# More FFN ring buffers, another order of quantising x and of the last attention steps, warming products gated by stages

### What is the reference?

```python
x = x + xattn(layernorm(x), ctx, ctx, Wq, bq, Wk, bk, Wv, bv, Wo, bo)   # x (8, 256, 256), ctx (8, 120, 256), 16 heads of 64
x = x + ffn(layernorm(x), clip_x, clip_down, w_gate, w_up, w_down)

def _act_fake_quant(x, clip_factor):
    scale = jax.nn.sigmoid(clip_factor) * jnp.max(jnp.abs(x)) / QMAX     # one maximum over the whole tensor
    return jnp.clip(_ste_round(x / scale), -QMAX - 1.0, QMAX) * scale

def ffn(x, clip_x, clip_down, w_gate, w_up, w_down):                     # inner width 704
    xq = _act_fake_quant(x, clip_x[0])
    gate = jnp.einsum('bsh,ih->bsi', xq, _weight_fake_quant(w_gate))
    up = jnp.einsum('bsh,ih->bsi', xq, _weight_fake_quant(w_up))
    h = _act_fake_quant(jax.nn.silu(gate) * up, clip_down[0])
    return jnp.einsum('bsi,hi->bsh', h, _weight_fake_quant(w_down))
```

### What does the change do?

The sil buffers become four and the up_sb buffers three. GpSimd starts on its part of x after the first two clips. The first piece of x that TensorE turned is copied back by VectorE instead of ScalarE. The warming products are split and gated by the semaphores of successive stages. The first half chunk of h is quantised in two tiles, one by VectorE and one by ScalarE. In the last attention steps the output slots, the transposes and VectorE's residues of them are in another order, and the clip scales are computed in step 31 instead of 28.

```diff
@@ -55,7 +55,8 @@
 UNITS = CH // 2 * IT
 UT = 2 * PT
 BY_VECTOR = (0, 2)
-WARM = (8, 12, 22, 4, 14, 5)
+WARM = (8, 12)
+SIL_RING, UP_RING = 4, 3
 HALF = SLOTS // 2
 
 
@@ -146,13 +147,13 @@
         ffn = ExitStack()
         peak = sb("peak", [P, 2], f32, ffn)
         peaks = sb("peaks", [P, UNITS], f32, ffn)
-        up_sb = sb("up_sb", [P, 2, UT], f32, ffn)
+        up_sb = sb("up_sb", [P, UP_RING, UT], f32, ffn)
         peak_row = sb("peak_row", [1, 4], f32, ffn)
         scales = sb("scales", [P, 4], f32, ffn)
         gscale = sb("gscale", [P, 2 * IT], f32, ffn)
         xq = sb("xq", [P, NT, DM], bf16, ffn)
         xqT = sb("xqT", [P, NT, KT, P], bf16, ffn)
-        sil = sb("sil", [P, 2, UT], f32, ffn)
+        sil = sb("sil", [P, SIL_RING, UT], f32, ffn)
         h = sb("h", [P, CH // 2, IT, UT], f32, ffn)
         hq = sb("hq", [P, CH // 2, IT, UT], bf16, ffn)
         y = sb("y", [P, NT, DM], f32, ffn)
@@ -285,7 +286,7 @@
         LOW_STEPS = {-1: ("Wq", 1), 0: ("Wv", 2), 1: ("Wq", 2), 2: ("Wv", 3), 3: ("Wq", 3)}
         WO_STEPS = {3: 0, 6: 1}
         WOLO_STEPS = {4: 0, 5: 1, 7: 2, 8: 3}
-        CLIP_STEP = 28
+        CLIP_STEP = 31
         STATS_STEPS = {-1: 1, 5: 2, 11: 3}
         LN1_STEPS = {0: (1, 0), 1: (1, 1), 7: (2, 0), 8: (2, 1), 13: (3, 0), 14: (3, 1)}
         X_STEPS = {1: 2, 6: 3}
@@ -342,6 +343,10 @@
         def n_dve(n):
 
             return n + 1 - n_pool(n)
+
+        def first_tile(tensor, t):
+
+            return tensor[:, 0, :, t * P:(t + 1) * P]
 
         def half_chunk(tensor, g):
 
@@ -588,7 +593,7 @@
                 nc.gpsimd.tensor_tensor(rstd[:, 2 * i:2 * i + 2], veps[:, 2 * i:2 * i + 2], minus_half[:, 0:2], ALU.pow).then_inc(pool_rstd, 1)
 
 
-            pool.wait_ge(scale_done, 1)
+            pool.wait_ge(xq_done, 2)
             for g in range(3, CH + 1):
                 xs = x_part(xh2, g)
                 nc.gpsimd.tensor_scalar(xs, xs, scales[:, 1:2], ROUND, ALU.mult, ALU.add).then_inc(xr_late, 1)
@@ -599,7 +604,7 @@
                 p = n_pool(n) - 1
                 pool.wait_ge(up_copied, p + 1)
                 pool.wait_ge(sil_done, n + 1)
-                nc.gpsimd.tensor_tensor(unit(h, n), up_sb[:, p % 2, :], sil[:, n % 2, :], ALU.mult).then_inc(h_pool, 1)
+                nc.gpsimd.tensor_tensor(unit(h, n), up_sb[:, p % UP_RING, :], sil[:, n % SIL_RING, :], ALU.mult).then_inc(h_pool, 1)
 
             for n in range(POOL_SUMS):
                 pool.wait_ge(y_done, n + 1)
@@ -744,27 +749,27 @@
             act.wait_ge(scale_done, 1)
             for g in range(3):
                 round_x(g)
-            transposed_x(0)
             transposed_x(1)
 
             act.wait_ge(gscale_done, 1)
             for n in range(UNITS):
                 act.wait_ge(gate_done, n + 1)
-                if n >= 2 and on_pool(n - 2):
-                    act.wait_ge(h_pool, n_pool(n - 2))
-                elif n >= 2:
-                    act.wait_ge(h_done, n_dve(n - 2))
-                nc.scalar.activation(sil[:, n % 2, :].rearrange("p (c t) -> p c t", c=2), gate_banks(n), ACT.Silu,
+                if n >= SIL_RING and on_pool(n - SIL_RING):
+                    act.wait_ge(h_pool, n_pool(n - SIL_RING))
+                elif n >= SIL_RING:
+                    act.wait_ge(h_done, n_dve(n - SIL_RING))
+                nc.scalar.activation(sil[:, n % SIL_RING, :].rearrange("p (c t) -> p c t", c=2), gate_banks(n), ACT.Silu,
                                      scale=gscale[:, n % IT:n % IT + 1]).then_inc(sil_done, 1)
                 if on_pool(n):
                     p = n_pool(n) - 1
                     act.wait_ge(up_done, n + 1)
-                    if p >= 2:
-                        act.wait_ge(h_pool, p - 1)
-                    nc.scalar.activation(up_sb[:, p % 2, :].rearrange("p (c t) -> p c t", c=2), up_banks(n), ACT.Copy,
+                    if p >= UP_RING:
+                        act.wait_ge(h_pool, p - UP_RING + 1)
+                    nc.scalar.activation(up_sb[:, p % UP_RING, :].rearrange("p (c t) -> p c t", c=2), up_banks(n), ACT.Copy,
                                          scale=gscale[:, IT + n % IT:IT + n % IT + 1]).then_inc(up_copied, 1)
 
             act.wait_ge(scale_done, 2)
+            nc.scalar.activation(first_tile(hq, 1).bitcast(i16), first_tile(h, 1), ACT.Copy, scale=scales[:, 3:4]).then_inc(hr_done, 1)
             for g in range(2 * CH):
                 if g not in BY_VECTOR:
                     nc.scalar.activation(half_chunk(hq, g).bitcast(i16), half_chunk(h, g), ACT.Copy, scale=scales[:, 3:4]).then_inc(hr_done, 1)
@@ -966,7 +971,7 @@
             def step(g):
 
                 transposed_weight(g - 1)
-                if g >= NSLOT - 1:
+                if g == NSLOT - 1:
                     transposed_outputs(g - 2)
                 if live(g + 1):
                     row_maxima(g + 1, 0)
@@ -975,7 +980,7 @@
                     keys_values(g + 2)
                 if live(g - 1):
                     divide(g - 1)
-                if live(g - 2) and g < NSLOT - 1:
+                if live(g - 2) and g != NSLOT - 1:
                     transposed_outputs(g - 2)
                 if live(g + 2):
                     queries(g + 2)
@@ -1039,11 +1044,17 @@
                     dve.wait_ge(xc_done, g - 2)
                     nc.vector.tensor_scalar(x_part(xq, g), x_part(xh2, g), ROUND, None, ALU.subtract).then_inc(xq_done, 1)
 
-            for g in range(3):
-                quantise_x(g)
-            dve.wait_ge(xqT_psum, 3)
-            nc.vector.tensor_copy(x_part(xqT, 2).rearrange("p t k c -> p k t c"),
-                                  xq_view(2).rearrange("p k (t c) -> p k t c", c=P)).then_inc(xqT_dve, 1)
+            def transposed_x(g):
+
+                dve.wait_ge(xqT_psum, g + 1)
+                nc.vector.tensor_copy(x_part(xqT, g).rearrange("p t k c -> p k t c"),
+                                      xq_view(g).rearrange("p k (t c) -> p k t c", c=P)).then_inc(xqT_dve, 1)
+
+            quantise_x(0)
+            quantise_x(1)
+            transposed_x(0)
+            quantise_x(2)
+            transposed_x(2)
             quantise_x(3)
             quantise_x(4)
 
@@ -1061,7 +1072,7 @@
                 dve.wait_ge(sil_done, n + 1)
                 nc.vector.scalar_tensor_tensor(out=unit(h, n).rearrange("p (c t) -> p c t", c=2), in0=up_banks(n),
                                                scalar=gscale[:, IT + n % IT:IT + n % IT + 1],
-                                               in1=sil[:, n % 2, :].rearrange("p (c t) -> p c t", c=2),
+                                               in1=sil[:, n % SIL_RING, :].rearrange("p (c t) -> p c t", c=2),
                                                op0=ALU.mult, op1=ALU.mult).then_inc(h_done, 1)
                 unit_peak(n - 1)
                 unit_peak(n)
@@ -1081,13 +1092,19 @@
                     ys = y[:, 2 * n:2 * n + 2, :]
                     nc.vector.tensor_tensor(ys, ys, x_sb[:, 2 * n:2 * n + 2, :], ALU.add).then_inc(res_late, 1)
 
-            for g in range(2 * CH):
-                if g in BY_VECTOR:
-                    nc.vector.tensor_scalar(half_chunk(hq, g).bitcast(i16), half_chunk(h, g), scales[:, 3:4], None,
-                                            ALU.mult).then_inc(hv_done, 1)
-                    dve.wait_ge(hv_done, BY_VECTOR.index(g) + 1)
-                else:
-                    dve.wait_ge(hr_done, len([i for i in range(g + 1) if i not in BY_VECTOR]))
+            def by_vector(dst, src, nth):
+
+                nc.vector.tensor_scalar(dst.bitcast(i16), src, scales[:, 3:4], None, ALU.mult).then_inc(hv_done, 1)
+                dve.wait_ge(hv_done, nth)
+
+            by_vector(first_tile(hq, 0), first_tile(h, 0), 1)
+            clipped(first_tile(hq, 0), h_first)
+            dve.wait_ge(hr_done, 1)
+            clipped(first_tile(hq, 1), hq_done)
+            by_vector(half_chunk(hq, 2), half_chunk(h, 2), 2)
+            for g in range(1, 2 * CH):
+                if g != 2:
+                    dve.wait_ge(hr_done, 2 if g == 1 else g)
                 clipped(half_chunk(hq, g), hq_done)
                 if g >= 2:
                     output(g - 2)
@@ -1286,32 +1303,36 @@
                     out_projection(m)
                 if live(g + 3):
                     keys_values(g + 3)
-                if g >= NSLOT - 1:
-                    last_out_slot(g - (NSLOT - 1))
+                if g == NSLOT:
+                    last_out_slot(0)
                 if live(g - 1):
                     transposed_outputs(g - 1)
                 transposed_weight(g)
 
             for g in STEPS:
                 step(g)
-            last_out_slot(HALF - 2)
-            last_out_slot(HALF - 1)
+            for i in range(1, HALF):
+                last_out_slot(i)
 
             for i in range(4):
                 pe.wait_ge(w_turned[i], 16)
 
             def spread_scale(which):
-                if which:
```

(40 more changed lines are left out.)

### What did one profiled run look like?

How to read it: one execution, slowest core, us unless ns; L and a number is a source line. 1 busy time by engine, 2 the same in 40 slices (tenths; PEclk the granted TensorE clock), 3 DMA queues, 4 the chain that set the end, 5 groups by cost and what they waited for, 6 DMA issues and landing times.

```text
span 286.7 us, 7843 instructions
## 1 busy us (share of the span) xinstructions
PE 258.9 (90%) x2984; PEld 188.8 (66%) x2986; DVE 233.6 (81%) x460; ACT 190.8 (67%) x513; POOL 204.1 (71%) x246
## 2 busy tenths in 40 slices
PE   4886999799999999999999999999999789996692
PEld 4644766567778888778887788888697334222381
DVE  4858898798877998888897998798966864878796
ACT  2367899758778677778767669878733067574660
POOL 2876999979977799997878688877581264554081
PEclk9889999999999999999999999999999969999799
DMA  7954467996968977797857694687772003000035
GB/s 233 350 185 88 99 146 144 155 201 146 156 144 120 181 140 135 154 113 148 112 77 104 66 127 77 75 121 103 150 113 54 0 15 59 3 1 0 0 112 183
DMA packets 95491, 32.90 MB, mean 115 GB/s; under 512 B 84613, under 2 KB 95198, under 8 KB 95454
## 3 DMA queue, kind: packets, MB, share of 16 engines
q1 hardware_dynamic: 95340, 32.39, 60.0%
q10 hardware_dynamic: 50, 0.01, 0.0%
q0 software_dynamic: 64, 0.00, 0.0%
HBM read 9.45 MB, written 2.10 MB: 40 GB/s over the span
## 4 chain that ended last, share of the span: by engine, by line
PE 63%; DVE 17%; POOL 10%; ACT 4%; DMA 3%; issue 2%; SPq 0%; POOLq 0%; DVEq 0%; ACTq 0%
PE high L1103 23%; PE low L1103 11%; PE pv L1103 7%; PE low L1162 6%; PE low L1215 4%; POOL prob L545 3%; PE low L1349 3%; PE low L1153 2%; PE pv L1349 2%; POOL prob L542 2%; DVE y L1076 2%; POOL h L602 2%; DMA probT<-prob 2%; DMA ctx_sb<-in_ctx 1%; DVE hq L1032 1%
## 5 line engine op out<-in xcount | busy, mean ns | idle before, releaser
L545 POOL TENSOR_TENSOR prob<-prob 128x480 f16<-128x480 f32 x64 | 70.7, 1105 | 5.3
L649 ACT ACTIVATE prob<-low,exp_bias 128x120 f32<-128x120 f32 x256 | 71.3, 361 | 2.2 <-ACT exp_bias L643 0.2
L542 POOL TENSOR_SCALAR prob<-prob 128x480 f16<-128x480 f32 x64 | 39.8, 622 | 25.5 <-ACT prob L649 24.7
L838 DVE TENSOR_REDUCE low<-low 128x4 f32<-128x480 f32 x64 | 39.1, 657 | 12.6 <-PE low L1162 12.3
L1103 PE MATMUL high<-xT,Wq_hi 128*128 128x512 f16 x128 | 38.9, 386 | 0.1
L1103 PE MATMUL pv<-v_hi,probT 120*128 120x65 f16 x512 | 28.9, 193 | 1.5 <-DMA probT<-prob 1.5
L1103 PEld LDWEIGHTS pv<-v_hi,probT 120*128 120x128 f16 x512 | 26.7, 97 | 5.2 <-DMA probT<-prob 1.6
L1103 PE MATMUL low<-Wo_hi,oT_hi 128*128 128x256 f16 x108 | 29.5, 273 | 0.0
L1103 PE MATMUL low<-Wo_hi,oT_lo 128*128 128x256 f16 x108 | 29.4, 272 | 0.0
L1103 PE MATMUL low<-Wo_lo,oT_hi 128*128 128x256 f16 x108 | 29.4, 272 | 0.0
L664 ACT ACTIVATE k_hi<-high,bk_sb 128x240 f16<-128x240 f32 x32 | 14.8, 464 | 20.4 <-PE high L1103 20.3
(11 more groups left out here) (187 smaller groups left out, 712.0 us busy)
## 6 DMA issues: line engine op xcount, KB each, us to landing
x_sb<-in_x SPq DMA_DIRECT2D x4, 512.0 KB, 4.0
out<-y SPq DMA_DIRECT2D x8, 256.0 KB, 2.2
Wk_stage<-in_L_xattn_Wk SPq DMA_DIRECT2D x4, 256.0 KB, 5.7
Wv_stage<-in_L_xattn_Wv SPq DMA_DIRECT2D x4, 256.0 KB, 5.9
Wq_stage<-in_L_xattn_Wq SPq DMA_DIRECT2D x4, 256.0 KB, 6.1
Wo_f<-in_L_xattn_Wo SPq DMA_DIRECT2D x1, 1024.0 KB, 9.1
probT<-prob SPq DMA_TRANSPOSE x64, 3.1
ctx_sb<-in_ctx SPq DMA_DIRECT2D x4, 240.0 KB, 4.3
```

The source lines that it names most:

```text
L542: nc.gpsimd.tensor_scalar(prob16[:, ring, hd, 0, :, 0:SK], prob[:, ring, hd], 1.0, 0.0, ALU.mult, ALU.add).then_inc(split_hi[hd], 1)
L545: nc.gpsimd.tensor_tensor(prob16[:, ring, hd, 1, :, 0:SK], prob[:, ring, hd], prob16[:, ring, hd, 0, :, 0:SK], ALU.subtract).then_inc(spli ...
L649: last = nc.scalar.activation(prob[:, ring, hd, u], S_bank[hd][:, u * SK:(u + 1) * SK], ACT.Exp, bias=exp_bias[:, ring, hd, u:u + 1], scal ...
L838: nc.vector.tensor_reduce(S_bank[hd][:, 4 * SK:4 * SK + 4], S_bank[hd][:, 0:4 * SK].rearrange("p (u k) -> p u k", u=4), X, ALU.max).then_i ...
```

### How fast was the old version?

| | |
|---|---|
| median of 3 runs | 288.78 us (287.9 to 289.73) |
| profiled execution: time, span | 288.5 us, 286.7 us |
| mean granted clock of TensorE | 0.974 |
| busy: TensorE | 258.9 us, 90% |
| busy: VectorE | 233.6 us, 81% |
| busy: GpSimd | 204.1 us, 71% |
| busy: ScalarE | 190.8 us, 67% |
| first and last silu of the FFN start | 235.2 us, 261.1 us |
| last maximum of h ends | 266.1 us |

### What happened to the run time?

Faster: a run takes 2.7% less time than it did.

The changed kernel takes 280.64 us (median of 4 runs, 279.39 to 281.9) against 288.34 us of the kernel before in the same comparison (median of 4, 287.47 to 289.73). The ratio is 0.9729 with a 95% interval of 0.9669 to 0.9789: 7.7 us faster. The profiled execution took 281.9 us, the longest of its four, and has a span of 279.7 us with a mean granted clock of 0.991 (before: 286.7 us and 0.974).

The account below looks back on a forecast made before the run. The prediction took the FFN loop's buffer ring as the largest term, with VectorE the next limit. Savings of 4.2 + 1.3 + 0.6 + 0.6 + 0.9 = 7.6 us gave 281.0 us, between 278.8 and 284.5.

Parts of the forecast that it names:

- a ring: FFN loop: ScalarE's up copy, GpSimd's 2.37 us product and next silu wait in turn, 4.65 us per two units; more buffers end it.
- The loop: Twelve FFN units, first VectorE product to last maximum: six pairs of 3.7 us make 22.3 instead of 26.6, saving 4.2 us.
- The feared gaps: FFN loop: gaps between VectorE's product (1.28 us) and two maxima (2.35 us), counted into about 3.7 us a pair.
- The clock term: Ahead of the FFN loop, TensorE's clock at 0.58 from 230 to 236 us: warming products spread over waits give back 1.3 us.
- the other order of x: Before the FFN loop: other copy order and GpSimd starting behind two clips make the first product start about 0.6 us earlier.
- The tail: After the FFN loop, VectorE is the limit; a half-size first piece saves about 0.6 us.
- The attention term: End of attention: VectorE's last division no longer waits, last output slots fill TensorE, 0.7 us; moved clip scales 0.2; together 0.9.
- Moving the clip scales: Last attention steps: the moved clip scales save 0.2 us.
- The way to the other side: FFN loop: warming gaps leave the clock at 1.2 GHz for half, 31.8 us instead of 26.6, kernel 292 us; no separate chance.

### Why was the prediction right in its sum and wrong in two of its terms?

**The main cause was named and holds.** The forecast was that more silu and up buffers break a ring (ScalarE's copy of up, GpSimd's product, the next silu) that paced the FFN loop. The buffers alone, put into the kernel before, took it to 282.63 us (ratio 0.9775), 2.25 of the 2.71% that the whole change brings (the intervals, 0.9725 to 0.9825 and 0.9669 to 0.9789, overlap); the whole change without them stayed at 287.62 us (ratio 0.9938). From the first VectorE product to the maximum over all units the loop took 26.59 us before, 20.96 after, 21.14 with the buffers alone and 26.96 with everything but them. The idle time that gave it away, 1.52 us ahead of every second silu with GpSimd's product as its releaser, is gone. The Trainium skill, Perfetto Trace Analysis, section Optimization Strategy, says that the same gap repeating on the engine that should be saturated can mean that there aren't buffers enough. The trace agrees on the buffers, but the gap stood on ScalarE, which was busy for only 3.43 of the 6 us from 248 us on, less than TensorE (5.44) and VectorE (4.57).

**The loop was mis-sized: 4.2 us forecast, 5.6 measured.** The step was the new period of two units, taken as 3.7 us: VectorE's 1.28 and 2.35 us with gaps between them. It is 3.44 us. Without waits the records of VectorE overlap, so their durations (3.6 us) are more than the engine needs. The period is also that of TensorE's sixteen products of 0.216 us, so both engines are full and no run tells which of them binds alone. The feared gaps were only in the waiting loop. Six pairs at 3.44 us make 20.6 us, close to the 20.96 measured. There is a slip in the forecast's arithmetic as well: six pairs of 3.7 us make 22.2 and would have saved 4.4 us, where 22.3 and 4.2 were written.

**The clock term was right about the place, and the other order of x brought nothing.** The forecast gave 1.3 us to warming ahead of the loop and 0.6 us to another order of quantising and copying x; measured were 1.62 us for both. With the old order put back and the new warming kept, the stage took 8.74 instead of 8.76 us (one run). With the old warming and the new order it took 10.59 us, at a clock of 0.73 and 0.70 from 230 to 242 us. So the 1.62 us go with the clock. How much that is differs between executions: with the buffers alone, the same instructions as before took 9.31 us here instead of 10.38, at a clock of 0.82 and 0.90 from 230 to 242 us. The step that failed is that an earlier first piece starts the loop earlier: the gate product needs the third piece as well, which TensorE turned 3.41 us behind the scale in both orders.

**The tail: 0.6 us forecast, 0.84 measured, but the reason was half wrong.** The forecast put it down to the half-size first piece. Before, VectorE idled 0.59 us for the first down product, which came late at a clock of 0.72 around 266 to 272 us; after, it does not idle there:

```profile
272.26 0.75 DVE L1076 SCALAR_TENSOR_TENSOR y<-low,scales,wd_scale_all 128x512 f32<-128x512 f32 x1 [0.59 <-PE low L1361]
...
265.32 0.74 DVE L1087 SCALAR_TENSOR_TENSOR y<-low,scales,wd_scale_all 128x512 f32<-128x512 f32 x1
```

The first line is from before, the second from after. Before, the twelve products of the first half chunk began 1.87 us behind the second scale; at the 1.48 us that twelve took after the change they would have ended at 3.35 us, ahead of VectorE, which was free at 3.88. So the clock accounts for the 0.59 us, and about 0.84 - 0.59 = 0.25 us are left for the smaller piece, an estimate, as it was not tried alone. With the old warming in the changed kernel the tail took 16.30 us instead of 14.81, with the smaller piece still in it.

**The attention term failed: 0.9 us forecast, 0 to 0.4 there.** Step of the forecast: VectorE's last division starts earlier, and the last output slots fill TensorE. From the last maximum of the scores on, the stage took 14.60 us before and 14.63 after; with the old order put back into the changed kernel it took 14.89 us and the kernel 280.92 us, and with the buffers alone in the kernel before, the old order too, 14.91 us. That is 0 to 0.3 us for the order. The last transposes of the outputs did come earlier, 10.63 us behind that maximum instead of 11.45. But this had been paid for: one output slot was moved behind the last weighted values, which then waited 0.92 us for the DMA that turns the probabilities, and three slots of 1.31 us instead of two stood behind the transposes. The work had only changed places around a wait. Moving the clip scales gave 0.1 us at most, not 0.2: from the row maxima near 140 us to the last ones it took 67.27 us in both profiles with the scales in step 28 and 67.17 to 67.24 us in the six with them in step 31.

**Sum.** Too little for the loop (1.4 us), the clock (0.3) and the tail (0.2) and too much for attention (about 0.9) and the order of x (0.6) nearly cancel, so that 281.0 us stood beside 280.64. That the buffers would be most of it was insight; that the rest came so close was luck. The way to the other side, a clock at 1.2 GHz for half of the loop, didn't happen in any profile: even with the old warming, ahead of the same buffers, the clock was back at 1.00 by 242 us, and the loop lost 0.34 us.

**What stays open.** With the old warming products and all the rest of the change the kernel took 284.65 us (ratio 0.9853, 0.9794 to 0.9911), yet the buffers alone, with the same warming and the old orders, gave 0.9775 (0.9725 to 0.9825). The intervals overlap. The four executions of the first lay between 282.46 and 286.21 us, and the clock was lower in its profile than in that of the second. Whether the new orders make the dip deeper when the warming is the old one, or only the executions differ, the runs don't tell. So what the new warming is worth is not pinned down either: 1.24% by these ratios when the rest is there, while everything but the buffers, the warming included, brought 0.62% over the kernel before.

### What carries over to other kernels?

When a product on a slow engine frees a buffer that an earlier engine waits for, follow the ring: here the period of 4.65 us was the sum of its members (1.11, 2.37 and 1.12 us, and the short issue times between them), and one buffer more replaced that sum by the busiest engines' own time. One additional silu buffer (three instead of two, up buffers left at two) gave the same loop of 20.96 us as four and three, in one run. Take a full engine's period from the distances between starts where it already runs without waits, and ask of every step brought forward which other input its consumer still needs.

### What did the runs show of the hardware?

TensorE's clock fell after short idle times. Before the change TensorE stood idle for 1.06, 0.79, 0.69 and 0.67 us within some 5 us, with few products between, and the granted clock was 0.58 in the 6 us from 230 us on, a mixture that lies mostly at 1.2 GHz. After the change the idle times were 0.95, 0.36, 0.63 and 0.35 us with more products between them, and the clock stayed at 1.00, 2.4 GHz, from 230 to 242 us in all five profiles that had the new warming. From TensorE's timelines, two lines of before and one of after:

```profile
228.71 0.38 PE L1310 MATMUL high<-peak_row,ones 1*128 1x2 f32 x2 [0.79 <-DVE peak_row L1021]
233.16 1.98 PE L1349 MATMUL low<-xqT,wgT 128*128 128x512 bf16 x4
...
229.84 0.38 PE L1326 MATMUL high<-peak_row,ones 1*128 1x2 f32 x2 [0.36 <-DVE peak_row L1026]
```

Four products of 512 columns took 1.98 us at the lower level and 1.03 us at the upper one.

The length of one idle time did not decide it. With everything of the change but the buffers, TensorE idled 1.93 us ahead of the second maximum (that of h), and the clock stayed at 1.00 from 260 to 272 us; with the old warming in the changed kernel it idled 1.63 and then 0.79 us around the same maximum, and the clock was 0.79 and 0.64 in these two stretches. The first of them:

```profile
264.32 1.04 PE L1143 MATMUL low<-wgT,identb 128*128 128x512 bf16 x4 [1.93 <-DVE peaks L1067]
```

The depth of the dip is not a property of the code alone. In the 6 us from the first scale on, and in the 6 us after them, the granted clock was 0.65 and 0.78 in the kernel before and 0.74 and 0.98 with the buffers alone, though the two execute the same instructions from the scale to VectorE's first product, which took 10.38 and 9.31 us. With all of the change but the warming it was 0.67 and 0.76. The Trainium skill, TensorE: Matmul & The Clock Gate, section What's actually happening, says of a kernel's start that the number of products at the low clock differs from run to run of the same kernel. The first two of these profiles show the same for a dip inside the kernel.

Back-to-back instructions of VectorE overlap in the records: a product of 1.27 us was followed 1.19 us after its start by the maxima, so that 3.61 us of durations took 3.44 us.
